# An adaLN attention and expert chain on one core: inverse roots by a polynomial, TensorE's early sums placed behind the chain's steps, three score rows and one value unit given to GpSimd

## The chip, the cores and the metric

The kernel runs on one core of a Trainium2 chip. TensorE (PE in the profile; its weight loads are PEld) multiplies matrices, VectorE (DVE) and ScalarE (ACT) work on rows of elements, GpSimd (POOL) does elementwise work beside them, and SyncE (SP) issues the transfers. The metric is the device time of one execution in microseconds (us); lower is better. Of three runs the kernel before took 590.24 us in the median.

## The reference, cut to what matters

Eight batches of 256 tokens with 128 features pass through two residual layers.

```
x = x + attn(cond(x))                    # layer 1: cond = 9 gated experts (silu(h Wg) * (h Wu)) Wd,
                                         # attn = retention (decayed linear attention), 16 heads of 8
x = x + ffn(cond2(x))                    # layer 2: cond2 = masked softmax pooling over the tokens
# in attn:  ln = (ret - mu) / jnp.sqrt(var + LN_EPS) * ln_gamma + ln_beta;  out = (ln * G) @ Wo + bo
# in ffn, per token t: attention over the 8 batches (T is the batch axis there)
scores = jnp.einsum('tbhd,sbhd->bhts', q, k) * scale
ctx    = jnp.einsum('bhts,sbhd->tbhd', softmax(scores), v)
h   = layernorm(x + ctx @ out_w.T + out_b)              # 1 / sqrt(var + 1e-5)
out = the one of 8 gelu experts that the router's top two name (the larger index)
y   = layernorm(h + out)                                # 1 / sqrt(var + 1e-5)
```

So an inverse square root is taken once for each batch in layer 1, and twice for each of the four groups of tokens in layer 2.

## The kernel before, in words

**Stages.** Batch 0 of the expert layer runs alone, then a loop runs batches 1 to 7: TensorE computes the experts of batch b in 18 units, and between the units it does the steps of the *chain* of batch b-1 (retention, its norm, the pooling of layer 2, the projection to q, k and v). After the loop the chain of the last batch runs by itself ("the last batch"). What is left of layer 2 then runs in four *groups*; group g has half of the tokens (j = g // 2) and four of the batches (rows t = 0 to 3 of the group). Group 0's attention over seven batches is taken early, inside the last chain, and merged with the last batch (`merge_last`). Then come, for each group, scores, softmax, values (one *value unit* for each of the four rows), output projection, layer norm, router, experts and second layer norm. TensorE's order in this part is written out by hand, with `BETWEEN` naming what stands between two experts; fillers (`keep_busy`, matmuls that nobody reads) stand where it would wait.

**The inverse root.** `guess` makes h = -(x + eps)/2 and a first g from the bits of h, in two VectorE steps; `newton` makes three steps (a = h g, c = a g, g = (c + 1.5) g) and is called three times. Each step waits for the one before (`stepper`). In layer 1 `rstd_begin` does the guess and one Newton round, one `hidden_values` of the next batch follows, and `rstd_end` does the other two rounds and two products `diag`; TensorE spreads `diag` by a matmul (L1707). In the last batch ScalarE makes `diag` (L791). In layer 2 `row_norm` calls `rsqrt_half` for the first norm of each group and for the second norm of groups 0 to 2; `finish_last` calls it for the last one.

**TensorE's early sums.** In the last batch VectorE makes group 0's products of seven batches (`old_values`, one unit for each row), and TensorE adds each unit's seven blocks into `acc` by seven matmuls with the identity (`old_sums(t, a, z)`: unit t, blocks a to z, line L1759; a matmul in fp32 stands as two in the trace). These sums stand among the chain's steps on TensorE's queue; `merge_last` waits for the last of them (`old_ready`).

**Scores and values.** A job (j, side, b, a, n) makes n rows of scores. GpSimd does the jobs of `POOL_SCORES` in their order, VectorE two of the last batch (`scores` behind `merge_last`). GpSimd then waits for group 0's onehot, multiplies and adds `hn` of group 0 (`scale_h(0)`), and does `values(2)`. In group 1 VectorE makes four units of value products from shares that lie in PSUM (`r0`): the units of `TURNED_SUMS` (0, 1 and 2) are summed over their 8 blocks by TensorE (`turn_value`, L1826), unit 3 by VectorE's reduce (L1186) and then turned by TensorE (`turn_values(1)`, L1840). In groups 2 and 3 GpSimd has three and two of the four units (`POOL_VALUES`).

## Time and profile before

| what | value |
|---|---|
| runs of the kernel before | 590.24 us median of 3 (589.57 to 590.73) |
| the profiled execution | 587.19 us, of which the span from first to last instruction is 585.4 us |
| mean granted TensorE clock | 0.991 of 2.4 GHz |
| busy in the span | PE 553.4, DVE 468.6, ACT 282.4, POOL 258.4 us |
| chain that ended last | PE 61%, DVE 19%, issue 11%, POOL 5% |
| expert loop with the chains of batches 0 to 6 | about 60 to 430 us |
| last batch and merge | about 430 to 470 us |
| groups 0 to 3 | about 470 to 585 us |

The rows below are quoted as the trace gives them. A row of the timeline has the start, the time taken, the engine, the line of the kernel, the operation, what it writes from what it reads, and how many instructions are merged in it; in brackets stands the idle time of the engine in front of it and what ended that. A start is in microseconds from the span's start.

### The profile page before, as it was taken

Reading aid. Unit: us, or ns where it says so; the run is one execution under the profiler, and the core shown is the slowest. Engines: PE = TensorE matmul, PEld = TensorE weight load, DVE = VectorE, ACT = ScalarE, POOL = GpSimd, SP = SyncE. Lnnn points to the kernel's source line nnn. Section 1 sums busy time; section 2 is a strip of 40 time slices with the busy share of each in tenths; the row PEclk is TensorE's granted clock in tenths of the full one; section 3 lists DMA queues with packets and bytes.
Section 4 is the critical chain, followed back from the end, with each engine's and each line's share of the span. In section 5 each row is a group of like instructions: output and inputs, shape, how many; then the busy total and the mean of one; then the engine's idle time right before and its main releaser. Section 6 shows DMA issues by size and latency. Waiting matters only on the chain.

```text
span 585.4 us, 11155 instructions
## 1 busy us (share of the span) xinstructions
PE 553.4 (95%) x3906; PEld 497.6 (85%) x3906; DVE 468.6 (80%) x904; ACT 282.4 (48%) x527; POOL 258.4 (44%) x238
## 2 busy tenths in 40 slices
PE   9899999999999999999999999999989999997994
PEld 8889898989998998999888988988966868775763
DVE  3797978788898879888888988798878798757575
ACT  6676355635554644555364435534623142652341
POOL 2755304041424413371626264435579733884122
PEclk9999999999999999999999999999999999998998
DMA  8910000100100110011011001203550000000001
GB/s 297 371 57 1 1 2 20 45 1 27 54 0 0 36 63 0 18 40 59 0 54 70 10 0 54 90 0 107 170 204 7 1 1 1 0 2 1 0 20 54
DMA packets 16585, 28.33 MB, mean 48 GB/s; under 512 B 1434, under 2 KB 11050, under 8 KB 16562
## 3 DMA queue, kind: packets, MB, share of 16 engines
q1 hardware_dynamic: 16562, 28.04, 14.0%
q8 instruction: 12, 0.20, 0.1%
q14 instruction: 11, 0.09, 0.0%
HBM read 22.40 MB, written 5.64 MB: 48 GB/s over the span
## 4 chain that ended last, share of the span: by engine, by line
PE 61%; DVE 19%; issue 11%; POOL 5%; DMA 1%; ACT 1%; DVEq 1%; SPq 0%; POOLq 0%; ACTq 0%
PE pu L308 5%; PE pu L310 5%; PE pu L309 5%; PE pg L308 4%; POOL state L538 4%; DVE state L1061 4%; PE pg L310 4%; PE pg L309 4%; PE acc L308 3%; DVE h_lo L1016 3%; PE acc L309 3%; PE acc L310 3%; PE r L1912 3%; PE acc L1912 3%; PE pu L1904 2%
## 5 line engine op out<-in xcount | busy, mean ns | idle before, releaser
L1031 DVE SCALAR_TENSOR_TENSOR hidden<-hidden,coef,pu 128x512 f32<-128x512 f32 x144 | 106.0, 740 | 60.0 <-PE pu L310 34.5
L827 ACT ACTIVATE hidden<-pg 128x512 f32<-128x512 f32 x144 | 85.3, 598 | 118.1 <-PE pg L310 109.7
L1016 DVE TENSOR_TENSOR h_lo<-hidden,h_hi 128x512 fp32r<-128x512 f32 x134 | 127.6, 954 | 0.9
L538 POOL TENSOR_TENSOR state<-state,qT 128x512 f32<-128x512 f32 x31 | 42.4, 1368 | 131.0 <-DVE state L1061 131.0
L742 ACT ACTIVATE h_hi<-hidden 128x512 fp32r<-128x512 f32 x120 | 75.2, 627 | 42.5 <-DVE hidden L1031 42.5
L308 PE MATMUL pg<-x_hi,w_hi 128*128 (+1 forms) x270 | 81.2, 301 | 0.0
L308 PE MATMUL acc<-h_hi,w_hi 128*128 128x256 f32 x268 | 78.9, 295 | 2.4 <-DVE h_lo L1016 2.4
L308 PE MATMUL pu<-x_hi,w_hi 128*128 (+1 forms) x270 | 77.9, 288 | 0.5 <-DVE hidden L1031 0.5
L309 PE MATMUL pu<-x_lo,w_hi 128*128 (+1 forms) x270 | 76.3, 283 | 0.0
L310 PE MATMUL pu<-x_hi,w_lo 128*128 (+1 forms) x270 | 76.3, 283 | 0.0
L310 PE MATMUL pg<-x_hi,w_lo 128*128 (+1 forms) x270 | 76.3, 282 | 0.0
L309 PE MATMUL pg<-x_lo,w_hi 128*128 (+1 forms) x270 | 76.2, 282 | 0.0
L309 PE MATMUL acc<-h_lo,w_hi 128*128 128x256 f32 x268 | 75.8, 283 | 0.0
L310 PE MATMUL acc<-h_hi,w_lo 128*128 128x256 f32 x268 | 75.7, 282 | 0.0
L308 PEld LDWEIGHTS acc<-h_hi,w_hi 128*128 128x128 f32 x268 | 51.3, 191 | 3.7 <-DVE h_lo L1016 3.2
L308 PEld LDWEIGHTS pg<-x_hi,w_hi 128*128 128x128 f32 x270 | 51.4, 190 | 2.6 <-issue 2.3
L308 PEld LDWEIGHTS pu<-x_hi,w_hi 128*128 128x128 f32 x270 | 51.7, 191 | 1.1 <-DVE hidden L1031 0.9
L309 PEld LDWEIGHTS pu<-x_lo,w_hi 128*128 128x128 f32 x270 | 51.7, 192 | 0.2
L310 PEld LDWEIGHTS pu<-x_hi,w_lo 128*128 128x128 f32 x270 | 51.7, 192 | 0.0
L309 PEld LDWEIGHTS acc<-h_lo,w_hi 128*128 128x128 f32 x268 | 51.3, 192 | 0.4
L309 PEld LDWEIGHTS pg<-x_lo,w_hi 128*128 128x128 f32 x270 | 51.4, 191 | 0.3
L310 PEld LDWEIGHTS pg<-x_hi,w_lo 128*128 128x128 f32 x270 | 51.4, 190 | 0.0
(302 smaller groups left out, 1258.4 us busy)
## 6 DMA issues: line engine op xcount, KB each, us to landing
qkvp_scratch<-stage SPq DMA_DIRECT2D x7, 512.0 KB, 2.6
att<-qkvp_scratch SPq DMA_DIRECT2D x2, 1536.0 KB, 7.1
w_raw_third<-experts SPq DMA_DIRECT2D x2, 768.0 KB, 6.6
w_raw_fourth<-experts SPq DMA_DIRECT2D x2, 768.0 KB, 6.7
w_raw<-experts SPq DMA_DIRECT2D x2, 768.0 KB, 6.4
kq<-qkvp_scratch SPq DMA_DIRECT2D x2, 768.0 KB, 4.9
kq<-qkvp_scratch SPq DMA_DIRECT2D x2, 640.0 KB, 4.2
x_sb<-xT SPq DMA_DIRECT2D x9, 128.0 KB, 2.9
```

Of the source, the lines that this page charges most:

```text
L308: pe.matmul(dst, l_hi, m_hi, start=start, stop=False)
L309: pe.matmul(dst, l_hi, m_lo, start=False, stop=False)
L310: return pe.matmul(dst, l_lo, m_hi, start=False, stop=stop)
L538: nc.gpsimd.tensor_tensor(s, s, qT[:, :].unsqueeze(1).broadcast_to((P, 2, T)), ALU.mult).then_inc(qs_done, 1)
L742: nc.scalar.activation(h_hi[:, s:s + 2 * T], hidden[:, s:s + 2 * T], ACT.Copy).then_inc(hi_done, 1)
L827: nc.scalar.activation(hidden[:, s:s + 2 * T], pg[n % 2][:, :], ACT.Silu).then_inc(silu_done, 1)
L1016: vec.tensor_tensor(h_lo[:, s:s + 2 * T], hidden[:, s:s + 2 * T], h_hi[:, s:s + 2 * T].bitcast(F32), ALU.subtract).then_inc(lo_done, 1)
L1031: vec.scalar_tensor_tensor(out=hidden[:, s:s + 2 * T], in0=hidden[:, s:s + 2 * T], scalar=coef[:, bass.ds(b * NE + n // 2, 1)], in1=pu[n % ...
L1061: vec.tensor_tensor_scan(state[:, m * 512:m * 512 + 512], const[:, K_DECAY:K_DECAY + 512], kv_slot(m, last), 0.0, ALU.mult, ALU.add).then_ ...
L1904: mmul(pu[n % 2][:, :], big_r[0:E, c], ohT_r[0:E, own], start=False, stop=True).then_inc(fpre_ready, 1)
L1912: last = mmul((acc, r0)[g % 2][:, q * P:(q + 1) * P], he[:, at:at + P], w2_sb[:, e * P:(e + 1) * P], start=False, stop=(e == E - 1 and q = ...
```

## The change

1. **Roots.** Newton's three rounds (nine steps) become seven steps: `root_begin` makes a = s h g and c = a g twice, once to SBUF and once to PSUM, and `root_end` evaluates a polynomial of the third degree in c, its running sums in PSUM. `RSTEPS` goes from 11 to 9. In the loop the first five steps stay ahead of `hidden_values`, and four follow instead of six.
2. **Early sums.** Three blocks of unit 2 move from ahead of the transposes of `ex` (n = 15) to behind them, four from ahead of the pooled product (n = 16) to behind it or to the end, and all of unit 3 to behind the q, k, v projection.
3. **Scores.** Job (0, "k", LAST, GT, 3), three score rows of group 1, goes from VectorE to GpSimd, behind a wait for the first step of `merge_last`; `softmax(1)` now waits for six of GpSimd's jobs, before for three.
4. **Values of group 1.** Unit 3 goes to GpSimd (from shares left in SBUF, which VectorE normalises first, `p_pool_done`); unit 2 is summed by VectorE's reduce and no longer by TensorE; GpSimd's `values(1)` takes the place of its wait for the onehot, ahead of `scale_h(0)`.

```diff
-NEWTON = 3
-RSTEPS = 2 + 3 * NEWTON
+RSTEPS = 9
...
+        poly_ret = r2[:, 16:16 + JT], r2[:, 24:24 + JT]
+        poly_now = pg[1][:, 4 * GT:5 * GT], pg[1][:, 6 * GT:7 * GT]
...
-                       (1, "k", LAST, 0, LAST), (1, "q", LAST, 0, B)]
-        SCORES_FOR = [1, 3, len(POOL_SCORES), len(POOL_SCORES)]
+                       (0, "k", LAST, GT, LAST - GT), (1, "k", LAST, 0, LAST), (1, "q", LAST, 0, B)]
+        SCORES_FOR = [1, 6, len(POOL_SCORES), len(POOL_SCORES)]
...
-        POOL_VALUES = [[], [], [1, 2, 3], [1, 3]]
-        TURNED_SUMS = [{}, {0: zf[:, :], 1: kq[:, 0:B * P], 2: ring_dve[:, B * P:2 * B * P]}, {}, {}]
+        POOL_VALUES = [[], [GT - 1], [1, 2, 3], [1, 3]]
+        TURNED_SUMS = [{}, {0: zf[:, :], 1: kq[:, 0:B * P]}, {}, {}]
...
-        BETWEEN = {(0, 0): [("turn_value", 0), ("turn_value", 1), ("turn_value", 2), ("turn_values", 1)],
+        BETWEEN = {(0, 0): [("turn_value", 0), ("turn_value", 1), ("turn_values", 1)],
...
+            pool.wait_ge(merge_step, 1)
             scores()
             scores()
+            scores()
             def values(g):
-                pool.wait_ge(p_done, g)
-                pool.wait_ge(atT_ready, g)
+                if g == 1:
+                    pool.wait_ge(p_pool_done, 1)
+                else:
+                    pool.wait_ge(p_done, g)
+                    pool.wait_ge(atT_ready, g)
...
-            pool.wait_ge(onehot_done, 1)
+            values(1)
             scale_h(0)
...
-            def newton(steps, h, a, c, g, dst):
-                steps(vec.tensor_tensor(a, h, g, ALU.mult))
+            def root_begin(steps, h, a, c, g, poly):
+                q, c_p = poly
+                steps(vec.scalar_tensor_tensor(out=a, in0=h, scalar=ROOT_SCALE, in1=g, op0=ALU.mult, op1=ALU.mult))
                 steps(vec.tensor_tensor(c, a, g, ALU.mult))
-                steps(vec.scalar_tensor_tensor(out=dst, in0=c, scalar=1.5, in1=g, op0=ALU.add, op1=ALU.mult))
+                steps(vec.tensor_tensor(c_p, a, g, ALU.mult))
+            def root_end(steps, a, c, g, poly, dst):
+                q, c_p = poly
+                steps(vec.scalar_tensor_tensor(out=q, in0=c_p, scalar=ROOT[3], in1=c, op0=ALU.add, op1=ALU.mult))
+                steps(vec.scalar_tensor_tensor(out=q, in0=q, scalar=ROOT[2], in1=c, op0=ALU.add, op1=ALU.mult))
+                steps(vec.scalar_tensor_tensor(out=a, in0=q, scalar=ROOT[1], in1=c, op0=ALU.add, op1=ALU.mult))
+                steps(vec.scalar_tensor_tensor(out=dst, in0=a, scalar=ROOT[0], in1=g, op0=ALU.add, op1=ALU.mult))
...
+                of_row = mx.unsqueeze(3).broadcast_to((P, GT, H, B))
+                if g >= 2:
+                    vec.tensor_tensor(by_head, by_head, of_row, ALU.mult).then_inc(p_done, 1)
+                else:
+                    t = GT - 1
+                    vec.tensor_tensor(by_head[:, t:GT], by_head[:, t:GT], of_row[:, t:GT], ALU.mult).then_inc(p_pool_done, 1)
+                    vec.tensor_tensor(r0[:, 0:t * H * B].rearrange("p (t h s) -> p t h s", t=t, s=B), by_head[:, 0:t],
+                                      of_row[:, 0:t], ALU.mult).then_inc(p_done, 1)
...
             merge_last()
-            scores((0, "k", LAST, GT, LAST - GT))
             scores((0, "q", LAST, 0, B))
```

How the instructions move is shown at three places. The first is TensorE in the last batch, from the early sums of unit 1 (`zf`) on; `ex` is the exponential of the pooling, `pT` its transpose. Before:

```order
L1759 MATMUL acc<-zf,ident 128x128 [waits old_prod]
L1759 MATMUL acc<-zf,ident 128x128 x6
L1759 MATMUL acc<-ring_dve,ident 128x128 [waits old_prod]
L1759 MATMUL acc<-ring_dve,ident 128x128 x2
L1732 MATMUL r<-ident,ex 128x128 [waits exp_done]
L1732 MATMUL r<-ident,ex 128x128 x3
L1759 MATMUL acc<-ring_dve,ident 128x128 x4
L1740 MATMUL r<-pT,x2n 128x256 [waits pt_done]
```

In the changed kernel:

```order
L1781 MATMUL acc<-zf,ident 128x128 [waits old_prod]
L1781 MATMUL acc<-zf,ident 128x128 x6
L1753 MATMUL r<-ident,ex 128x128 [waits exp_done]
L1753 MATMUL r<-ident,ex 128x128 x3
L1781 MATMUL acc<-ring_dve,ident 128x128 [waits old_prod]
L1781 MATMUL acc<-ring_dve,ident 128x128 x2
L1761 MATMUL r<-pT,x2n 128x256 [waits pt_done]
```

The three sums of unit 2 that stood ahead of the transposes now stand behind them.

The second place is VectorE in group 1, from the second part of the routing bias (`b_parts`) to the end of the values; `smx` holds the reciprocals, `r` is `r0` in PSUM. Before:

```order
L1442 SCALAR_TENSOR_TENSOR b_parts<-b_hi,const,b_sb 16x128 [waits b2_hi_done,onehot_done]
L1353 TENSOR_REDUCE ssm<-sc 128x64 [waits fexp_done]
L1354 RECIPROCAL smx<-ssm 128x64 [waits norm_step]
L1356 TENSOR_TENSOR r<-sc,smx 128x512 [waits norm_step]
L396 TENSOR_TENSOR zf<-att_116,r 128x1024 [waits sum_dve,atT_ready,p_done]
L396 TENSOR_TENSOR kq<-att_116,r 128x1024
L396 TENSOR_TENSOR ring_dve<-att_116,r 128x1024
L396 TENSOR_TENSOR ring_dve<-att_116,r 128x1024 [waits sum_dve]
L1186 TENSOR_REDUCE atn<-ring_dve 128x128 [waits prod_dve]
```

In the changed kernel:

```order
L1465 SCALAR_TENSOR_TENSOR b_parts<-b_hi,const,b_sb 16x128 [waits b2_hi_done,onehot_done]
L1371 TENSOR_REDUCE ssm<-sc 128x64 [waits fexp_done]
L1372 RECIPROCAL smx<-ssm 128x64 [waits norm_step]
L1378 TENSOR_TENSOR sc<-sc,smx 128x128 [waits norm_step]
L1379 TENSOR_TENSOR r<-sc,smx 128x384
L401 TENSOR_TENSOR zf<-att_116,r 128x1024 [waits sum_dve,atT_ready,p_done]
L401 TENSOR_TENSOR kq<-att_116,r 128x1024
L401 TENSOR_TENSOR ring_dve<-att_116,r 128x1024
L1204 TENSOR_REDUCE atn<-ring_dve 128x128 [waits prod_dve]
```

One of four products is gone, and the normalisation has become two instructions.

The third place is GpSimd from its last score row to the first value unit of group 2. Before:

```order
L614 TENSOR_TENSOR sc<-ring_pool 128x8x16 [waits tree_pool]
L678 TENSOR_TENSOR hn<-hn,row_bc 128x512 [waits hT_ready,onehot_done]
L680 TENSOR_TENSOR hn<-hn,row_bc 128x512 [waits h_step]
L396 TENSOR_TENSOR ring_pool<-att_117,sc 128x1024 [waits score_pool,atT_ready,p_done]
L614 TENSOR_TENSOR ring_pool<-ring_pool 128x512 [waits tree_pool]
```

In the changed kernel:

```order
L619 TENSOR_TENSOR sc<-ring_pool 128x8x16 [waits tree_pool]
L401 TENSOR_TENSOR ring_pool<-att_116,sc 128x1024 [waits score_pool,p_pool_done]
L619 TENSOR_TENSOR ring_pool<-ring_pool 128x512 [waits tree_pool]
L619 TENSOR_TENSOR ring_pool<-ring_pool 128x256 [waits tree_pool]
L619 TENSOR_TENSOR atn<-ring_pool 128x128 [waits tree_pool]
L688 TENSOR_TENSOR hn<-hn,row_bc 128x512 [waits hT_ready]
L690 TENSOR_TENSOR hn<-hn,row_bc 128x512 [waits h_step]
L401 TENSOR_TENSOR ring_pool<-att_117,sc 128x1024 [waits score_pool,sum_pool,atT_ready,p_done]
```

The unit of group 1 (four instructions) stands ahead of `scale_h(0)`, which no longer waits for the onehot.

## Rows read from the trace of the kernel before

**Rows 1.** The page's first part: busy us, share of the span, instructions.

```profile
PE 553.4 (95%) x3906; PEld 497.6 (85%) x3906; DVE 468.6 (80%) x904; ACT 282.4 (48%) x527; POOL 258.4 (44%) x238
```

**Rows 2.** Waits of weight loads, stretches 280:300 and 400:407: us, times, longest.

```profile
PEld r L1707 <- DVE diag L1097: 0.4, 1, 0.4
...
PEld r L1707 <- DVE diag L1097: 0.9, 1, 0.9
```

**Rows 3.** Timeline, last batch: first and last of eleven root steps, TensorE behind.

```profile
443.87 0.16 DVE L1037 TENSOR_SCALAR nw<-r 128x2 f32<-128x2 f32 x1 [0.24 <-PE r L1702]
...
445.81 0.16 DVE L1044 SCALAR_TENSOR_TENSOR nw<-nw,r 128x2 f32<-128x2 f32 x1
...
446.74 0.70 PE L1707 MATMUL r<-diag,ones 128*128 128x256 f32 x2 [0.74 <-ACT diag L791]
```

**Rows 4.** Timeline, last batch: end of the exponentials, TensorE, the copy behind.

```profile
453.05 0.18 ACT L748 ACTIVATION_READ_ACCUMULATOR ex<-mk,mxn 128x1 f32 x1
...
453.23 0.83 PE L1759 MATMUL acc<-ring_dve,ident 128*128 128x128 f32 x6
453.90 0.60 PE L1732 MATMUL r<-ident,ex 128*128 128x128 f32 x4
...
454.54 0.69 DVE L1300 COPY pT<-r 128x512 f32<-128x512 f32 x1 [1.09 <-PE r L1732]
```

**Rows 5.** Timeline, merge of the last batch up to group 0's output.

```profile
456.04 2.34 POOL L647 TENSOR_TENSOR w_lo<-w_raw,w_hi 128x1024 fp32r<-128x1024 f32 x1
...
458.85 0.69 DVE L1230 TENSOR_TENSOR kq<-att 128x512 f32<-128x512 f32 x1
...
464.86 0.55 DVE L371 TENSOR_TENSOR ring_dve<-att,r 128x384 f32<-128x384 f32 x1
...
466.62 1.16 PE L1849 MATMUL pg<-projw,ctxT 128*128 128x128 f32 x8
...
468.30 0.68 DVE L1433 TENSOR_TENSOR hn<-pg,att 128x512 f32<-128x512 f32 x1
```

**Rows 6.** Timeline, TensorE, first expert of group 0.

```profile
476.99 0.47 PE L308 MATMUL pu<-hT_hi,w_hi 128*128 128x512 f32 x1 [1.05 <-DVE hT_lo L1450]
```

**Rows 7.** Timeline, from group 0's onehot to the turned values of group 1.

```profile
479.98 1.47 DVE L1442 SCALAR_TENSOR_TENSOR b_parts<-b_hi,const,b_sb 16x128 fp32r<-16x128 f32 x1
480.03 1.29 POOL L678 TENSOR_TENSOR hn<-hn,row_bc 128x512 f32<-128x512 f32 x1 [8.75 <-DVE onehot L1482]
...
483.40 1.22 DVE L396 TENSOR_TENSOR zf<-att,r 128x1024 f32<-128x1024 f32 x1
483.44 1.16 PE L1912 MATMUL acc<-w_sb,he 128*128 128x128 f32 x8
484.77 2.02 PE L1826 MATMUL pg<-ident,zf 128*128 128x128 f32 x16 [0.17 <-DVE zf L396]
...
488.05 1.93 DVE L1186 TENSOR_REDUCE atn<-ring_dve 128x128 f32<-128x1024 f32 x1
490.20 0.27 PE L1840 MATMUL pg<-ident,atn 128*128 128x128 f32 x1
```

**Rows 8.** Timeline, GpSimd's value units of group 2 and VectorE beside them.

```profile
491.97 2.13 POOL L396 TENSOR_TENSOR ring_pool<-att,sc 128x1024 f32<-128x1024 f32 x1 [9.30 <-DVE sc L1356]
492.72 0.69 DVE L1433 TENSOR_TENSOR hn<-pg,att 128x512 f32<-128x512 f32 x1 [0.83 <-PE pg L1849]
496.88 2.13 POOL L396 TENSOR_TENSOR ring_pool<-att,sc 128x1024 f32<-128x1024 f32 x1
497.91 1.65 DVE L1347 TENSOR_TENSOR sc<-sc,smx 128x512 f32<-128x512 f32 x1
```

**Rows 9.** Timeline, TensorE turns the values of group 3.

```profile
537.41 1.09 PE L1840 MATMUL pg<-ident,atn 128*128 128x128 f32 x4 [2.41 <-issue]
```

**Rows 10.** Stretch by windows: us; busy PE, PEld, DVE, ACT, POOL; clock, DMA.

```profile
537.40:543.90 6.50, 6.49 (x25) 5.32 (x25) 0.51 (x1) 1.28 (x2) 0.00 (x0) 0.50 0.01 3
```

**Rows 11.** Timeline, VectorE takes the last experts' sum.

```profile
576.66 0.69 DVE L1501 TENSOR_TENSOR zf<-r,hn 128x512 f32<-128x512 f32 x1 [3.66 <-PE r L1912]
```

More of the change, by code:

```diff
@@ L40 @@
 MAGIC_HALF = MAGIC - float(1 << 22) - float(1 << 30)
+ROOT_SCALE = 1.4470966240805725
+ROOT = (2.4630224386167185, 4.544472744745854, 5.65648950153789, 3.723003771313137)
 WQ, WK, WV, WGATE = range(0, 4 * P, P)
@@ L278, in build @@
             sem(n) for n in ("soft_step", "norm_step", "fexp_done", "p_done"))
+        p_pool_done = sem("p_pool_done")
         atT_ready, ctx_done, proj_ready, y_done = sem("atT_ready"), sem("ctx_done"), sem("proj_ready"), sem("y_done")
@@ L368, in score_products @@
             in0, in1 = att3(j)[:, a:a + n, other:other + P], att3(j)[:, b, own:own + P]
-            if j == 0 and b == LAST:
+            if done is prod_dve and b == LAST:
                 in1 = own_row[:, own:own + P]
@@ L388, in shares_of @@
         def shares_of(g, i):
-            if g == 1:
+            if g == 1 and i not in POOL_VALUES[g]:
                 return r0[:, i * H * B:(i + 1) * H * B].rearrange("p (h s) -> p s h", s=B)
@@ L1086, in rstd_begin @@
                 guess(st, h, g_ret, r2[:, 0:JT], RET_EPS)
-                newton(st, h, a, c, g_ret, g_ret)
+                root_begin(st, h, a, c, g_ret, poly_ret)
             def rstd_end(pb, last):
@@ L1092, in rstd_end @@
                 st = stepper(rstd_step, pb * (RSTEPS + JT) + 5)
-                for k in range(1, NEWTON):
-                    newton(st, h, a, c, g_ret, g if k == NEWTON - 1 else g_ret)
+                root_end(st, a, c, g_ret, poly_ret, g)
                 if not last:
@@ L1354, in softmax_norm @@
                 st(vec.reciprocal(mx, sm))
-                to = by_head if g >= 2 else r0[:, :].rearrange("p (t h s) -> p t h s", t=GT, s=B)
-                vec.tensor_tensor(to, by_head, mx.unsqueeze(3).broadcast_to((P, GT, H, B)),
-                                  ALU.mult).then_inc(p_done, 1)
+                of_row = mx.unsqueeze(3).broadcast_to((P, GT, H, B))
[6 more added lines that the diff above has]
+                                      of_row[:, 0:t], ALU.mult).then_inc(p_done, 1)
             def values(g, units=None):
@@ L1387, in rsqrt_half @@
                 guess(steps, h, g_now, src, eps)
-                for _ in range(NEWTON):
-                    newton(steps, h, a, c, g_now, g_now)
+                root_begin(steps, h, a, c, g_now, poly_now)
+                root_end(steps, a, c, g_now, poly_now, g_now)
                 return g_now
@@ L1415, in row_norm @@
                                          op1=ALU.mult).then_inc(done, 1)
-                norm_steps[0] = base + 2 + 3 * NEWTON
+                norm_steps[0] = base + RSTEPS
                 dve.wait_ge(done, before + 2)
@@ L1727, in chain @@
                         old_sums(1, 0, LAST)
-                        old_sums(2, 0, 3)
                     pe.wait_ge(exp_done, JT * pb + JT)
@@ L1736, in chain @@
                     if isinstance(pb, int):
-                        old_sums(2, 3, LAST)
+                        old_sums(2, 0, 3)
                     pe.wait_ge(pt_done, b)
@@ L1744, in chain @@
                     if isinstance(pb, int):
-                        old_sums(3, 0, 2)
+                        old_sums(2, 3, 5)
                     pe.wait_ge(plT_done, b)
@@ L1751, in chain @@
                     if isinstance(pb, int):
-                        old_sums(3, 2, LAST).then_inc(old_ready, 1)
+                        old_sums(2, 5, LAST)
+                        old_sums(3, 0, LAST).then_inc(old_ready, 1)
             def old_sums(t, a, z):
```

## The prediction

> **What bounds the kernel now.** The page's first part comes first: TensorE is busy 553.4 of 585.4 us, VectorE 80%, GpSimd 44% [rows 1]. So time is won where TensorE waits, where it does work that another engine can take, and at the end, where it has finished. The waits by engine say where it waits in the loop: in the chain's step L1707 TensorE's weight load stands still for VectorE's `diag` in three of the loop's seven passes, for 0.4 us in the first of them and 0.9 in the last; in the other four it doesn't [rows 2]. The timeline then shows the last batch as a relay of short steps in which every delay is passed on: eleven root steps, `diag`, the spread [rows 3]; exponentials, transposes, copy [rows 4]; merge, projection, `hn` [rows 5]. In group 1 TensorE itself is the bound: from 484.77 to 490.20 it only turns and sums values [rows 7]. At 537.41 it has waited 2.41 us for group 3's values, and the granted clock of the next stretch is 0.50, the lower of its two levels (1.2 of 2.4 GHz) [rows 9, 10]. At 576.66 VectorE takes over, and the last root runs with nothing beside it [rows 11].
>
> **The change part by part.** *Roots.* From the first to the last of eleven steps pass 1.94 us, ten intervals of 0.194 [rows 3]; two steps less are 0.39 us. The trace has no step that reads and writes PSUM on so few columns. The nearest row is a step that writes SBUF from SBUF and PSUM, 0.16 [rows 3], so I take 0.194 again. If each of the seven new steps took 0.06 more, the 0.39 would be gone; so a root saves between 0 and 0.39. Where it counts: in the three passes that wait, since neither 0.9 nor 0.4 is less than 0.39: 3 x 0.39 = 1.17 us. VectorE and everything it feeds moves with it, so nothing behind it gives it back unless operations meet GpSimd's differently. The bounds are 0 and 7 x 0.39 = 2.7; four passes show no such wait, so the third of the seven is taken. In the last batch it counts fully (TensorE waits 0.74 there [rows 3]), in group 0's norm and in the last root too. In groups 1 to 3 the other norms lie beside TensorE's experts and are costed at nothing; were that cover gone, 0.39 each.
>
> *Early sums.* The exponentials end at 453.05 + 0.18 = 453.23. TensorE then does three sums (six instructions) that take until 453.90 before it may transpose [rows 4]. VectorE has waited 1.09 for those transposes. Behind the sums of unit 1 the transposes now start about 0.05 after the exponentials, 453.28: a gain of 0.62. The moved sums fill the waits behind; the last of them (nine, eighteen instructions of 0.83 / 6 = 0.14 us, 2.5 us) must be in `acc` before the merge's product. Between `kq`, the merge's first step [rows 5], and that product stand ten more steps of VectorE, and behind the sums TensorE has only fillers, so I cost them at nothing; were they late, each 0.14.
>
> *Merge.* With 0.39 + 0.62 the step `kq` would start at 457.84, before at 458.85. But GpSimd's `w_lo` runs from 456.04 to 458.38 [rows 5], and `w_lo` isn't moved by the roots. What two such operations do to each other is seen at 497.91: VectorE's `sc - smx`, both operands in SBUF, takes 1.65 instead of 0.69 and ends 0.55 after GpSimd's product (496.88 + 2.13 = 499.01) [rows 8]. So it waited for GpSimd's instruction. The `hn` of group 1 at 492.72, with one operand in PSUM, takes its 0.69 beside the same kind of product. `kq` then ends at 458.38 + 0.55 = 458.93 instead of 459.54: 0.61 of the 1.01 is left.
>
> *Scores.* VectorE reaches group 0's `hn` at 468.30 without a wait, while the projection was ready at 466.62 + 1.16 = 467.78 [rows 5]. Without the product of 0.55 and its reduce (taken as long, the same 384 elements) VectorE comes 1.1 earlier and the projection decides: 467.83 - 0.61 = 467.22, a gain of 1.08. On GpSimd the three rows cost at most what a value unit does, 4.9 us (491.97 to 496.88 [rows 8]), and at least their share of it, 3/8, 1.8; I take 2.4. It starts at about 459, and GpSimd's last two jobs then end at about 471, 9 us ahead of its next work [rows 7]. With group 0's root the gain up to the onehot is 1.08 + 0.39 = 1.47: it comes at 478.5. TensorE's fillers don't bind, since it waits 1.05 for `hT_lo` behind them [rows 6].
>
> *Group 1.* The 16-row `b_parts` takes 1.47 at 479.98, because GpSimd's `scale_h(0)`, released by the same onehot, holds until 480.03 + 1.29 = 481.32 [rows 7]. With GpSimd waiting for `p_pool_done` instead it is free: at least 0.13, what is left of it after 481.32, at most the 0.55 of 384 columns [rows 5]; I take 0.3, 1.15 less. VectorE's first product (483.40) comes to 480.8, its result to 482.0. TensorE gets there only when its first expert is done. 48 matmuls of values take 490.20 - 484.77 = 5.43, 0.113 us each; at that pace the expert's eight from 483.44 on are issued by 484.35, and 1.47 less is 482.9. From then on it has 32 matmuls and not 48, 3.6 us: 486.5 [rows 7]. Unit 2 on VectorE: product until 484.3, reduce of 1.93 until 486.25. Unit 3 on GpSimd: from about 480.75, behind the second half of the normalisation, 4.9 us, so 485.65. Both are in time, VectorE by only 0.3. The values are turned from 486.5 on, by two transposes and not one (0.1 more): 486.6 against 490.20, with 0.05 for a semaphore TensorE is ahead by **3.55 us** (this includes the 1.47). Up to group 3's wait, which begins at 535.0, it is TensorE's own rows that follow each other, so it keeps this.
>
> Giving a unit to GpSimd is dear by itself: 4.9 us [rows 8] against 1.22 + 1.93 = 3.15 on VectorE [rows 7]. The Trainium skill (GPSIMD Engine Reference, section 4.1 "Engine selection") speaks against it: elementwise work belongs on VectorE, GpSimd being about twice as slow with two inputs. By that rule the unit is a loss of 1.75 us where its end is waited for; by these rows GpSimd stands idle for 8.75 us at that place, and its end isn't waited for.
>
> Group 3's wait of 2.41 and the clock behind it hang on TensorE's own earlier steps; they move along unchanged. The last root gives 0.39.
>
> **Sum:** 1.17 + 3.55 + 0.39 = 5.11 us. The profiled execution took 587.19 (span 585.4 and 1.8 around it): 582.1. That execution lies 3.05 below the median of the runs; I carry the difference over: 590.24 - 5.11 = **585.1 us**. Its own range is 584.0 to 586.2: the loop's gain from 0.4 to 1.6, group 1 within 0.5.
>
> **The rivals.** *GpSimd gets the ports first.* When the first half of group 1's normalisation is written, GpSimd's product may start before VectorE's second half. VectorE's half then comes 2.13 us later, its unit 2 ends at about 488.4 and not 486.25, TensorE turns at 488.45 and 1.9 us are lost: 587.0. For it: both want the operands within 0.1 us, and such a loss is in rows 8. Against it: VectorE's second instruction follows without a semaphore, GpSimd's needs one. The Trainium skill (SBUF — State Buffer, section "SBUF: two separate sides") gives the pair of ports for a whole instruction to whichever starts first, so by it the starting order alone decides; what rows 8 show agrees. Chance 0.10.
>
> *The roots give nothing,* because steps on PSUM are 0.06 slower: 1.17, 0.39 in the last batch, 0.39 in group 0 and 0.39 at the end are gone, 585.1 + 2.3 = 587.4. Against it: the old steps read PSUM too, at 0.16 [rows 3]. Chance 0.07.
>
> *Group 3's wait closes.* If VectorE's products there meet GpSimd's one instruction (1.27 us) earlier, the wait of 2.41 shrinks to 1.1, and the clock may stay at 2.4 GHz. 6.5 us at half the clock [rows 10] are 3.25 us of lost work: 585.1 - 1.3 - 3.25 = 580.6. Chance 0.10.
>
> *Slower: TensorE waits for GpSimd's unit of group 1.* `turn_values(1)` now waits for `sum_pool`. Each microsecond that the unit ends after 486.5 is paid in full, and if the wait grows to about the 2.4 us of group 3, the clock falls too, 3.25 more. From a unit that ends at 489.0, 3.3 later than I have it, the kernel is slower: 585.1 + 2.5 + 3.25 = 590.9. For it: four dependent GpSimd instructions that can each be held by VectorE. Against it: VectorE's operations in that time read PSUM, and the 0.69 at 492.72, beside a GpSimd product, wasn't held [rows 8]. Chance 0.04.
>
> *The change does little:* the loop's and group 1's gains are taken back by other meetings on the ports, 589.5 to 591. Chance 0.04.
>
> **How the numbers follow.** The forecast as summed has 0.65. 0.2% of the time, 1.2 us, is about what a measurement of this kernel can tell from no change. Faster: the forecast, the first three rivals, less a little for what I haven't seen, 0.90; within 0.2%: 0.04; slower: 0.06. The range takes in the forecast, the first two rivals (587.0, 587.4) and part of the third (a shorter wait with the clock as before, 583.8): 582.0 to 587.7, which leaves out the rest of the third and the last two, under 0.2.
>
> **What the profile will show.** Root steps: nine in a row 0.19 apart; L1707's waits 0.39 shorter in three passes. Transposes of `ex` within 0.1 of the exponentials' end. `kq` stretched to about 1.1 behind `w_lo`. `hn` of group 0 directly behind the projection. `b_parts` at 0.3. Turned sums of 16 matmuls twice, then the transposes without a wait; GpSimd's unit done about 1 us ahead. The wait of 2.4 and one stretch at 0.50 as before. I am wrong if VectorE's 384-column half of the normalisation takes over 1 us, if `turn_values(1)` waits, or if the stretch at half the clock is gone or there are two.

## The result, and the profile after

| | before | after | forecast |
|---|---|---|---|
| median, us | 590.33 (589.57 to 590.73, 4 runs) | 581.72 (579.53 to 582.11, 4 runs) | 585.1 (582.0 to 587.7) |
| ratio to before, 95% interval | | 0.985 (0.982 to 0.988) | 0.991 |
| profiled execution | 587.19, span 585.4 | 582.11, span 580.3 | 582.1 |

The change made the kernel faster by 8.6 us, and the forecast, 5.1, lies outside the measured interval. The profiled executions differ by 5.08 us, almost exactly what the forecast says; but that agreement is chance: the following rows show that the time lies elsewhere than forecast.

The page's first part of the changed kernel ([rows 1] before): TensorE's busy time hardly moves, VectorE's falls by 12 us, GpSimd's grows by 8.

```profile
PE 552.8 (95%) x3891; PEld 498.4 (86%) x3891; DVE 456.6 (79%) x870; ACT 282.3 (49%) x527; POOL 266.3 (46%) x246
```

To see where time went, I cut both executions at two instructions that both have: the first gather of the loop's first chain, and the first gather of the last batch. First, the timeline of the kernel before at these two:

```profile
73.13 0.70 PE L1660 MATMUL r<-state,gather_w 128*128 128x256 f32 x2 [0.81 <-POOL state L538]
...
437.14 0.70 PE L1660 MATMUL r<-state,gather_w 128*128 128x256 f32 x2 [0.46 <-POOL state L538]
```

The same of the changed kernel, and between them the two waits for `diag` that are left ([rows 2] before):

```profile
75.00 0.70 PE L1682 MATMUL r<-state,gather_w 128*128 128x256 f32 x2 [0.81 <-POOL state L543]
...
349.17 0.70 PE L1729 MATMUL r<-diag,ones 128*128 128x256 f32 x2 [0.33 <-DVE diag L1115]
...
404.94 0.70 PE L1729 MATMUL r<-diag,ones 128*128 128x256 f32 x2 [0.31 <-DVE diag L1115]
...
435.86 0.48 PE L1682 MATMUL r<-state,gather_w 128*128 128x256 f32 x1 [0.51 <-POOL state L543]
```

The changed kernel begins 1.87 us later and is 3.15 us shorter from there to the last batch (360.86 against 364.01). Neither number is one of the forecast's. The later begin goes with TensorE's pace in the first microseconds. Timeline of before:

```profile
5.68 0.28 PE L1597 MATMUL pg<-x_lo,w_hi 128*128 128x256 f32 x1
5.80 0.28 PE L1596 MATMUL pg<-x_hi,w_hi 128*128 128x256 f32 x1
```

and of the changed kernel, where this goes on until 10.2:

```profile
6.14 0.41 PE L1619 MATMUL pg<-x_lo,w_hi 128*128 128x256 f32 x1
6.35 0.41 PE L1618 MATMUL pg<-x_hi,w_hi 128*128 128x256 f32 x1
```

Matmuls of the same shape come 0.12 apart in the one and 0.21 in the other, on code that the change doesn't touch. The last batch went as the forecast has it. Its timeline in the changed kernel ([rows 4, 5] before):

```profile
451.33 0.19 ACT L758 ACTIVATION_READ_ACCUMULATOR ex<-mk,mxn 128x1 f32 x1
451.57 0.14 PEld L1753 LDWEIGHTS r<-ident,ex 128*128 128x128 f32 x1
...
454.66 2.35 POOL L652 TENSOR_TENSOR w_lo<-w_raw,w_hi 128x1024 fp32r<-128x1024 f32 x1
...
456.58 0.99 DVE L1248 TENSOR_TENSOR kq<-att 128x512 f32<-128x512 f32 x1
...
465.85 0.69 DVE L1456 TENSOR_TENSOR hn<-pg,att 128x512 f32<-128x512 f32 x1 [0.49 <-PE pg L1871]
...
477.18 0.34 DVE L1465 SCALAR_TENSOR_TENSOR b_parts<-b_hi,const,b_sb 16x128 fp32r<-16x128 f32 x1
```

The transposes of `ex` begin 0.05 behind the exponentials. `kq` is stretched to 0.99 and ends 0.56 behind GpSimd's `w_lo`. Counted from the last batch's first gather, `kq` ends 0.69 earlier than before (forecast 0.61), `hn` comes 1.17 earlier (1.08), `b_parts` 1.52 (1.47), and it takes 0.34 (0.30). Group 1 follows ([rows 7] before):

```profile
479.11 2.39 POOL L401 TENSOR_TENSOR ring_pool<-att,sc 128x1024 f32<-128x1024 f32 x1 [9.68 <-DVE sc L1378]
...
483.06 1.95 DVE L1204 TENSOR_REDUCE atn<-ring_dve 128x128 f32<-128x1024 f32 x1
...
483.74 0.46 POOL L619 TENSOR_TENSOR atn<-ring_pool 128x128 f32<-128x128 f32 x1
...
485.04 1.95 PE L1848 MATMUL pg<-ident,kq 128*128 128x128 f32 x16
486.83 0.38 PE L1862 MATMUL pg<-ident,atn 128*128 128x128 f32 x2
```

VectorE's unit ends at 485.01 and GpSimd's at 484.20, so TensorE turns them without a wait. But counted from the last batch's gather TensorE is only 2.09 ahead here, not 3.55. The windows of this execution show why (stretch, its us, busy time and count of PE, PEld, DVE, ACT, POOL, granted clock, DMA; [rows 9, 10] before):

```profile
474.60:478.00 3.40, 3.40 (x10) 2.63 (x9) 3.16 (x10) 0.88 (x2) 0.00 (x0) 0.50 0.00 0
478.00:534.00 56.00, 53.07 (x323) 40.55 (x321) 39.52 (x86) 24.45 (x39) 43.67 (x35) 1.00 0.00 1
536.10:539.40 3.30, 3.30 (x17) 3.30 (x16) 0.07 (x1) 0.43 (x1) 0.00 (x0) 0.50 0.02 5
```

The one stretch of 6.8 us at 1.2 GHz behind group 3's wait has become two of 3.4 us: one behind TensorE's wait of 0.98 for `hT_lo` (before it had waited there 1.05 and the clock stayed), one behind group 3's wait, which is still 2.30. From group 3's values to the end the changed kernel takes 46.26, the one before 47.99: 1.73 less, where the forecast had 0.39. So the question for the experiments was which of this belongs to the change, and which to the execution.

### The profile page after: what moved, and what is told of

It reads as the page before. It is cut to its first block, busy times and chain, and to the rows that moved or that the text cites. A ratio compares the mean times of both kernels' runs of the same rounds, so it can differ in the third digit from the quotient of the medians.

```text
span 580.3 us, 11087 instructions
## 1 busy us (share of the span) xinstructions
PE 552.8 (95%) x3891; PEld 498.4 (86%) x3891; DVE 456.6 (79%) x870; ACT 282.3 (49%) x527; POOL 266.3 (46%) x246
## 4 chain that ended last, share of the span: by engine, by line
PE 68%; DVE 15%; issue 9%; POOL 5%; ACT 1%; DMA 1%; DVEq 1%; POOLq 0%; ACTq 0%
PE pu L313 5%; PE pu L315 5%; PE pu L314 5%; PE pg L313 4%; POOL state L543 4%; PE acc L313 4%; PE pg L315 4%; PE pg L314 4%; PE acc L314 4%; PE acc L315 4%; DVE state L1080 4%; DVE h_lo L1026 3%; PE acc L1934 3%; PE r L1934 3%; PE pu L1926 2%
## 5 line engine op out<-in xcount | busy, mean ns | idle before, releaser
L1026 DVE TENSOR_TENSOR h_lo<-hidden,h_hi 128x512 fp32r<-128x512 f32 x134 | 124.4, 930 | 0.9
```

What stands on the lines that cost most here:

```text
L1026: vec.tensor_tensor(h_lo[:, s:s + 2 * T], hidden[:, s:s + 2 * T], h_hi[:, s:s + 2 * T].bitcast(F32), ALU.subtract).then_inc(lo_done, 1)
```

## The experiments

All are the changed kernel with one edit, or the kernel before where that is said. Each of the three groups (1 to 4, 5 to 8, 9 to 12) ran on one chip of its own, with the kernel before beside it. The changed kernel as it is ran in the first group alone; runs 5 to 7 are therefore compared with it by parts of the profiles, and their medians by the ratio to the kernel before.

**1 and 2. Both kernels as they are,** five rounds each.

> The kernel before, unchanged. Asked is where the 3.05 us lie by which its profiled execution (587.19) was under its median (590.24), a difference that the prediction carried over to the changed kernel. Theory A (the executions differ in TensorE's pace, not the kernels): the profiled execution of before was a lucky one. Its TensorE matmuls of 128x256 come 0.12 us apart from 5.5 us on, those of the changed kernel's profiled execution come 0.21 apart until 10.2 and its first gather wait begins 1.87 later. So the new profiled execution begins its first gather at 75.0 and not at 73.1 if it takes 589 to 591, and its loop's passes are as in the rows shown (53.3, 52.9, 53.0, 53.0, 54.3, 55.5). Rival B (the 3 us lie in the loop): the first gather begins at 73.1 again, and an execution of 590 has loop passes that are longer by some 3 us in sum. Rival C: it is outside the span, and the span is 585.4 again. All expect a ratio of 1.000.

Measured: the kernel before had 589.08 and 588.67 us in the median (12 and 24 executions, from 586.56 to 591.77), and a mean granted clock from 0.980 to 0.991. Its new profile begins the first gather at 73.46 and takes 362.36 to the last batch, so an execution of 588.8 needs neither the late begin of A nor B's longer loop. What it has is three stretches at the lower level of the clock, by windows:

```profile
476.20:479.50 3.30, 3.30 (x9) 2.56 (x8) 3.06 (x8) 0.77 (x2) 0.79 (x1) 0.50 0.00 0
...
534.20:544.30 10.10, 8.38 (x33) 6.83 (x32) 3.73 (x4) 1.60 (x3) 0.00 (x0) 0.50 0.01 2
...
561.50:564.80 3.30, 3.30 (x12) 2.55 (x12) 2.99 (x19) 1.45 (x3) 1.66 (x2) 0.50 0.02 5
```

They lie behind the wait for `hT_lo`, around group 3's and behind a wait of 0.68 for the turned onehot of group 3. Theory A holds in that the executions differ in TensorE's pace, but the late begin that it expected didn't come: the start is only one of two places. The span is 587.0, so the time isn't outside it either, as rival C had it.

> The changed kernel, unchanged, to have its time and its profile beside the others on one chip. Theory A (start and half-clock stretches differ from execution to execution): its first gather begins at 73 to 75 and its stretches at half the clock are two of 3.4 us, or one, at the waits of 0.98 and 2.30 us; the time is 579.5 to 582.1, the ratio 0.985. Rival B (the changed kernel always starts at the slow pace and always has two stretches): the first gather begins at 75.0, two stretches, 581.7 within 0.3.

Measured: 582.22 (579.83 to 582.67, 6 executions), ratio 0.988 (0.985 to 0.991), clock 0.991 to 0.994. On this chip the change is worth 6.45 us (588.67 - 582.22), less than the 8.6 of the first comparison. The profile begins at 75.04 again, and its last batch at 436.76; it has one stretch at the lower clock, 6.8 us behind group 3's wait, and none at `hT_lo`:

```profile
533.00:539.40 6.40, 5.92 (x21) 4.76 (x22) 0.98 (x2) 1.28 (x2) 0.00 (x0) 0.50 0.01 3
```

So the changed kernel too has different stretches in different executions: B is wrong, A holds.

**3. Newton's steps again.**

```diff
-                root_begin(steps, h, a, c, g_now, poly_now)
-                root_end(steps, a, c, g_now, poly_now, g_now)
+                for _ in range(NEWTON):
+                    newton(steps, h, a, c, g_now, g_now)
```

(and the same in `rstd_begin` and `rstd_end`.)

> The changed kernel with Newton's nine steps for the inverse root, as before. Theory A (the terms of the prediction): three passes of the loop 0.39 longer each, 0.39 at the last root, 0.39 in the last batch of which the meeting with GpSimd's instruction hides none now, 0.39 in group 0's norm: 1.17 + 0.39 in the loop and at the end, up to 0.8 more between: 1.6 to 2.4 slower than the changed kernel. Rival B (the roots are worth more in the loop: the profiled executions lose 3.15 us between the first gather and that of the last batch, and with it a wait of 0.68 for the pooled product's operand and 0.97 of the wait for the last hidden values): the loop is 3.1 longer, 3.5 to 4.3 in all. Rival C: nothing (the steps with their sums in PSUM are slower), under 0.5.

Measured: 583.63, 1.4 above the changed kernel on that chip; its loop takes 362.20. That is the kernel before's 362.36 and not 364.01: B falls, and only some 1.3 of the 3.15 of the two first profiles were the roots'. The 1.4 are a little under theory A's 1.6 to 2.4; by the profiles it is 1.3 in the loop, 0.76 up to group 3's values and 0.38 behind them (47.79 against run 2's 47.41), 2.4 in all.

**4. Group 1's values as before.**

```diff
-        POOL_VALUES = [[], [GT - 1], [1, 2, 3], [1, 3]]
-        TURNED_SUMS = [{}, {0: zf[:, :], 1: kq[:, 0:B * P]}, {}, {}]
+        POOL_VALUES = [[], [], [1, 2, 3], [1, 3]]
+        TURNED_SUMS = [{}, {0: zf[:, :], 1: kq[:, 0:B * P], 2: ring_dve[:, 0:B * P]}, {}, {}]
```

(and one normalisation, GpSimd's `scale_h(0)` behind the onehot.)

> The changed kernel with group 1's values as before: four units by VectorE, three of them summed by TensorE, GpSimd waits for the onehot and multiplies hn first; the third unit's products lie in the other half of their buffer. Theory A (TensorE is the bound in group 1): 16 more matmuls of 0.113 make 1.8, the 16-row routing bias is held again by GpSimd's product, which TensorE does not wait for: 1.8 to 2.3 slower than the changed kernel, and group 3's wait begins so much later. Rival B (the wait of 2.3 us in group 3 swallows it, as what ends last there is VectorE's own work, which comes no later): under 0.5. Rival C (the full 3.55 of the prediction hangs on this part alone): 3.5.

Measured: 584.38 (581.17 to 588.67), 2.2 above the changed kernel, with a clock from 0.980 to 0.994. `b_parts` takes 1.47 again. From the last batch's gather to group 3's turned values it takes 98.79 where the changed kernel without a stretch on the way (run 2) takes 96.73: 2.06, theory A.

**5. The early sums where they were.**

```diff
                         old_sums(1, 0, LAST)
+                        old_sums(2, 0, 3)
                     pe.wait_ge(exp_done, JT * pb + JT)
```

(and the other two moves undone.)

> The changed kernel with TensorE's early sums where they stood before (three blocks of unit 2 ahead of the transposes, and so on). Theory A (the term of the prediction): the transposes come 0.62 later, the merge's first step with them; that step is stretched from 0.69 to 0.99 in the changed kernel because it meets GpSimd's instruction, and behind that instruction's end it would take its 0.69, so 0.3 us slower than the changed kernel. Rival B: the whole 0.62 or more, because the sums hold up other steps too. Rival C: nothing, because TensorE's fillers behind decide.

Measured: 581.48 (580.78 to 583.46), ratio 0.990 (0.987 to 0.993). Timeline:

```profile
454.24 2.35 POOL L652 TENSOR_TENSOR w_lo<-w_raw,w_hi 128x1024 fp32r<-128x1024 f32 x1
...
456.66 0.69 DVE L1248 TENSOR_TENSOR kq<-att 128x512 f32<-128x512 f32 x1
```

`kq` begins 0.37 later from the last batch's gather than in the changed kernel, but now takes 0.69 and not 0.99, so it ends only 0.07 later, and group 3's values are turned as early as ever (96.69 from the gather, 96.73 in run 2). By itself this part gives nothing: what it gains is waited for at GpSimd's instruction. Rival C's result, by another mechanism.

**6. The three score rows on VectorE again.**

```diff
             merge_last()
+            scores((0, "k", LAST, GT, LAST - GT))
             scores((0, "q", LAST, 0, B))
```

> The changed kernel with the three score rows of group 1 on VectorE again. Theory A (the term of the prediction): group 0's output, its norm and its onehot come 1.1 us later and TensorE's first expert of group 0 with them: 1.1 slower than the changed kernel. Rival B: the fillers and the half clock behind the wait of 0.98 decide when TensorE turns the onehot (478.6, although the onehot is there at 477.1), so most of it is hidden: 0 to 0.5.

Measured: 579.98 (578.24 to 582.69), ratio 0.987 (0.983 to 0.990) where run 2 has 0.988: not slower at all. Timeline:

```profile
463.18 0.55 DVE L1202 TENSOR_REDUCE sc<-ring_dve 128x48 f32<-128x384 f32 x1
...
466.03 0.68 DVE L1454 TENSOR_TENSOR hn<-pg,att 128x512 f32<-128x512 f32 x1
```

From the last batch's gather `hn` comes 0.45 later than in the changed kernel, since there VectorE waits 0.49 for the projection, and group 3's values 0.34 later (97.07 against 96.73). Three of its six executions have a mean clock of 0.996, which one in ten of the changed kernel has: a difference of 0.34 is hidden by that. Neither theory's 1.1 nor its sign can be read from the median; the rows are nearest to B.

**7 and 8. Fillers in the waits.** In 7, nine matmuls that nobody reads in group 3's wait; in 8 four more in the wait for `hT_lo` and two in each wait for a turned onehot.

```diff
                     pe.wait_ge(ctx_done, g)
+                if g == 3:
+                    keep_busy(9, pg[0])
                 pe.wait_ge(sum_dve, sums_until[g])
...
             router(0)
+            keep_busy(4)
             pe.wait_ge(w1_lo_done, 1)
```

> The changed kernel with nine fillers of 128x512 (0.22 us each at 2.4 GHz) in TensorE's wait of 2.30 us for group 3's values, into the bank that the values are then turned into. Theory A (the stretches at half the clock are set by TensorE's waits, and make the executions of one kernel differ): the granted clock stays 1.00 behind that place; 1.7 us per stretch of 3.4 that is gone, so 1.7 to 3.4 faster than the changed kernel, with a mean clock of 0.994 to 0.997. Rival B (the stretches come from elsewhere): the same time and the same clock as the changed kernel. Rival C (the fillers end after the values are there): up to 0.3 slower.

Measured: 580.06 (578.26 to 581.85), ratio 0.987 (0.984 to 0.990), with a mean clock from 0.989 to 0.996. By windows its profile has a stretch behind the unfilled wait for `hT_lo`, and none behind the filled one:

```profile
473.60:476.90 3.30, 3.30 (x9) 2.52 (x9) 3.06 (x10) 0.81 (x2) 0.00 (x0) 0.50 0.00 0
...
533.00:572.00 39.00, 35.60 (x208) 26.38 (x208) 23.70 (x112) 15.32 (x26) 10.18 (x8) 1.00 0.05 15
```

Group 3's values come no later (98.15 against 98.18 in the changed kernel's first profile, each with one stretch before it), so C is out; from there to the end it takes 44.68 and not 46.26. At this place theory A holds; the mean clock lies in its range in three of six executions, as the other waits are not filled.

> As the kernel before this one, and four more fillers in the wait of 0.98 for the last part of group 0's hidden values and two each in the two waits of 0.68 for the turned onehot of groups 2 and 3. Theory A: no stretch at half the clock but the one at the very end, a mean clock of 0.997 in all executions; two times only, with the slow pace until 10.4 us at the start or without it, some 1.9 apart: 577 and 579. Rival B: stretches at half the clock as before, 579.5 to 582.7.

Measured: 579.68 (578.22 to 580.03), ratio 0.986 (0.983 to 0.989), clock 0.995 or 0.996 in all executions, no stretch at 0.50 in its profile from the last batch to 571 us. Theory A, though not its two separate times of 577 and 579. The Trainium skill (TensorE: Matmul & The Clock Gate, "HAM oscillation — how this bites in real kernels") tells of a kernel whose waits, long ones for transfers, slow TensorE's clock again and again; these runs agree that it is the waits, but here they are of 0.68 to 2.41 us, and the clock falls behind them in some executions and stays in others.

**9 and 10. Both kernels with the same fillers:** the comparison at an equal clock.

> The kernel before with the same fillers in its waits of 1.05, 2.41 and twice 0.68 us as the changed kernel had in the run before, so that neither has a stretch at half the clock but the one at the very end. Theory A (at an equal clock the change is worth the terms of the prediction, and what the runs gave beyond 5.1 us was the clock): a mean clock of 0.995 to 0.997, executions of 583.4 to 585.8, and the changed kernel with fillers faster by 1.35 in the loop + 3.5 up to group 3's values + 0.35 at the last root = 5.2. Rival B (the change is worth 7 us at any clock): faster by 7. Rival C (before's spread is not the clock's): executions from 585 to 591 as without the fillers.

> The changed kernel with fillers in its four waits, again, to be compared on one chip with the kernel before that has the same fillers. Theory A: 578.2 to 580.0 as in its first run, 5.2 less than the kernel before with fillers. Rival B: 7 less.

Measured: 583.74 (582.55 to 585.28, clock 0.994 to 0.997) and 578.53 (578.30 to 578.88, clock 0.995 to 0.997): 5.21 us apart, by the spread of the executions give or take a microsecond. Against the kernel before as it was, 589.48 on that chip, the ratios are 0.991 (0.988 to 0.995) and 0.982 (0.979 to 0.986). By windows neither has a stretch at the lower clock behind group 3's wait; first the kernel before with fillers, then the changed one:

```profile
535.70:577.00 41.30, 36.04 (x210) 26.68 (x210) 26.34 (x131) 15.32 (x26) 10.16 (x8) 1.00 0.07 20
...
531.80:572.00 40.20, 36.04 (x210) 26.68 (x210) 24.64 (x118) 15.31 (x26) 10.16 (x8) 1.00 0.07 20
```

The two timelines, at the two gathers and where group 3's values are turned, the kernel before with fillers first:

```profile
73.29 1.13 PE L1660 MATMUL r<-state,gather_w 128*128 128x256 f32 x4 [0.80 <-POOL state L538]
...
435.42 0.92 PE L1660 MATMUL r<-state,gather_w 128*128 128x256 f32 x3 [0.43 <-POOL state L538]
...
535.75 0.66 PE L1842 MATMUL pg<-ident,atn 128*128 128x128 f32 x4 [0.35 <-DVE atn L1186]
```

The changed kernel with fillers:

```profile
73.38 1.13 PE L1682 MATMUL r<-state,gather_w 128*128 128x256 f32 x4 [0.81 <-POOL state L543]
...
435.11 1.13 PE L1682 MATMUL r<-state,gather_w 128*128 128x256 f32 x4 [0.42 <-POOL state L543]
...
531.85 0.66 PE L1864 MATMUL pg<-ident,atn 128*128 128x128 f32 x4 [0.28 <-DVE atn L1204]
```

From the last batch's gather to group 3's turned values 100.33 against 96.74: 3.59; from there to the end 45.05 against 44.65: 0.40. Both are theory A's to a tenth, and so is the median; B's 7 and C's unchanged spread fall. The loop is only 0.40 shorter in these two profiles, where A had 1.35, because run 10's execution has an extra wait (last section).

**11. Fillers, and group 1's values as before.**

> The changed kernel with fillers in its four waits, and group 1's values as before (four units by VectorE, three summed by TensorE). Theory A (16 matmuls more on the engine that is the bound there): 2.0 slower than the changed kernel with fillers, 580.2 to 582.0, at the same clock, and much less spread than without fillers (581.2 to 588.7). Rival B (its spread without fillers was not the clock's): spread as without fillers.

Measured: 581.99 (579.33 to 582.15), 3.5 above run 10 in the median, but the profiles differ by 2.0 where the values are: 98.75 against 96.74. So A holds for the part. Its five executions still spread over 2.8 us at a clock of 0.995 to 0.997, and the one with a profile is the fastest of them; what makes the others longer isn't known. The start and the loop's extra waits (last section), which fillers don't touch, are candidates.

**12. A third unit of group 3 on GpSimd,** with fillers in the other three waits: a version that should beat both.

```diff
-        POOL_VALUES = [[], [GT - 1], [1, 2, 3], [1, 3]]
+        POOL_VALUES = [[], [GT - 1], [1, 2, 3], [1, 2, 3]]
```

> The changed kernel with fillers in the waits of 0.98 and twice 0.68, and a third value unit of group 3 on GpSimd in place of fillers in the wait of 2.30. GpSimd's third unit ends 4.9 us after its second (519.7 in the changed kernel's profile), at 524.6; VectorE's one unit 3.1 us earlier than its second, at 530.8, and TensorE comes at 531.7. Theory A: no wait there, 2.3 us less than the changed kernel with fillers, so 576 to 577.7. Rival B (GpSimd's instruction holds up VectorE's part of group 2's hidden values, which takes 1.68 at 522.0 already, or GpSimd's own later work comes late): a gain under 1.

Measured: 575.51 (574.56 to 576.33), ratio 0.978 (0.974 to 0.981): 3.02 less than run 10 and 13.97 less than the kernel before on that chip. Theory A, with a little more than its 2.3. Timeline:

```profile
521.47 0.46 POOL L619 TENSOR_TENSOR atn<-ring_pool 128x128 f32<-128x128 f32 x1
...
523.25 1.27 POOL L690 TENSOR_TENSOR hn<-hn,row_bc 128x512 f32<-128x512 f32 x1
523.31 2.29 DVE L401 TENSOR_TENSOR ring_dve<-att,sc 128x1024 f32<-128x1024 f32 x1
...
525.64 1.96 DVE L1204 TENSOR_REDUCE atn<-ring_dve 128x128 f32<-128x1024 f32 x1
...
528.16 0.60 PE L1862 MATMUL pg<-ident,atn 128*128 128x128 f32 x4
```

GpSimd is done with its third unit at 521.93, VectorE with its one at 527.60, and TensorE doesn't wait. After group 1's unit it is the second that pays on the slower engine, because its end isn't waited for there. The Trainium skill (Perfetto Trace Analysis, "Optimizing Scalar/DVE Operations") doubts that work moved between these two engines helps, because they share a port. These runs differ: a meeting is seen (VectorE's product takes 2.29 here beside GpSimd's `hn`, and 1.20 at 530.83 in the changed kernel, where GpSimd does nothing), and the move still gives 2.65 from the last batch's gather to here (94.09 against 96.74).

The profiles in one table, in us: the loop from the first gather to that of the last batch, from there to group 3's turned values, from there to the span's end, and what was at 0.50 in between (not counting the last few us of every execution).

| profile of | loop | to group 3's values | to the end | at 0.50 |
|---|---|---|---|---|
| before | 364.01 | 100.27 | 47.99 | 6.8 behind group 3's wait |
| 1 before again | 362.36 | 101.36 | 49.82 | 3.4, 10.2, 3.4 |
| 9 before + fillers | 362.13 | 100.33 | 45.05 | none |
| after | 360.86 | 98.18 | 46.26 | 3.4 behind `hT_lo`, 3.4 |
| 2 after again | 361.72 | 96.73 | 47.41 | 6.8 behind group 3's wait |
| 3 Newton's steps | 362.20 | 98.94 | 47.79 | 3.4 behind `hT_lo`, 6.8 |
| 4 values undone | 361.00 | 98.79 | 50.75 | 6.8, 6.8 |
| 5 sums undone | 361.01 | 96.69 | 47.54 | 6.8 |
| 6 scores undone | 361.91 | 97.07 | 46.24 | 3.4 |
| 7 one filler place | 361.85 | 98.15 | 44.68 | 3.4 behind `hT_lo` |
| 10 after + fillers | 361.73 | 96.74 | 44.65 | none |
| 8 after + fillers | 361.81 | 96.57 | 44.68 | none |
| 11 values undone + fillers | 360.94 | 98.75 | 44.63 | none |
| 12 third unit + fillers | 360.88 | 94.09 | 44.64 | none |

## Why the prediction was right in its parts and wrong in its number

**The step that failed** is the last of the sum: "That execution lies 3.05 below the median of the runs; I carry the difference over". It treats the difference as a constant of both kernels. It was a property of one execution. The same kernel before took from 585.08 to 591.77 in 59 more executions, with medians of 588.67, 587.01 and 589.48 on three chips, and 50 of the 59 had a mean clock under the 0.991 of the profiled one. The changed kernel's two profiled executions lie 0.39 and 0.45 above their medians (582.11 and 581.72, 582.67 and 582.22). So the term stood at 3.05 and measured -0.4, and that is the whole error of 3.4.

Of the changed kernel's ten executions (579.53 to 582.67) only one has a mean clock under 0.991. Fewer us at the lower clock are a second gain, and the forecast had none of it. How large it is isn't settled. On the chip of runs 9 and 10 the kernel before loses 589.48 - 583.74 = 5.74 us to what fillers take away; the changed kernel wasn't run without them there, and its first 581.72 is 3.19 above 578.53. Taken so, the 8.5 between 590.24 and 581.72 are 0.76 (590.24 was above that chip's median) + 5.74 + 5.21 - 3.19, a sum that comes out by construction. On the one chip where both ran as they are (runs 1 and 2) the difference is 6.45, with an interval that reaches down to 5.2, and 582.22 lies inside the forecast's range. So part of the 8.6 is chance too.

The 5.08 between the first two profiles is luck. By parts the changed kernel is 1.87 later at the start, then 3.15, 2.09 and 1.73 shorter, against forecasts of 0, 1.17, 3.55 and 0.39; only the sum agrees. The step "Group 3's wait of 2.41 and the clock behind it hang on TensorE's own earlier steps; they move along unchanged" was right on the wait (2.30) and wrong on the clock, which differs between executions of one kernel. Two stretches at half the clock were the prediction's own sign of being wrong, and the first profile has two.

The forecast's "own range" is added up wrong: a loop gain of 0.4 to 1.6 and 0.5 either way for group 1 give 584.2 to 586.4.

Why the kernel before falls to the lower level more often than the changed one, whose waits are as long, stays open: run 4, with only the values undone, has it again (0.980 to 0.994), and no run tells which of its waits makes the difference.

**The loop, 1.17.** Without the extra waits of the last section, profiles with Newton's steps (runs 1, 3 and 9) take 362.13 to 362.36, those with the polynomial 360.86 to 361.01 (the first profile and runs 4, 5, 11 and 12): 1.3. The size is right, and the place in part: TensorE's waits for `diag` are 0.33 and 0.31 in two passes and gone in the third, where run 9 has 0.57, 0.75 and 0.23. That is 0.24, 0.44 and 0.23 less, 0.9 together and not 0.39 each. The rest lies in two passes that the prediction took to have no wait: there the weight load waited 0.15 and 0.09, and run 9's third and fourth passes are 0.20 and 0.14 longer than run 12's. The kernel before's own profile had two extra waits on top, 1.65 us, that no root sets.

**Up to group 3, 3.55.** 100.33 against 96.74 and 96.57: 3.6 to 3.8. Right; that the changed kernel's own profile shows 2.09 is one stretch at half the clock. Undone one at a time, the parts give values 2.06 and scores 0.34, sums 0. Run 3, with Newton's steps, takes 98.94 there against 98.18, both with one stretch on the way: 0.76. Together that is 3.2; where the remaining 0.4 come from was not tried. The sums gain nothing by themselves because GpSimd's `w_lo` ends no earlier (run 5); whether they gain something together with the other parts isn't shown.

**The last root, 0.39:** 45.05 against 44.65. Right.

**The rivals.** GpSimd didn't get the ports first (VectorE's half began at 478.95, GpSimd's product at 479.11). The steps on PSUM were no slower: in the last batch 1.57 us from the first to the last of nine, 0.196 apart. Group 3's wait didn't close; where it was filled, the 6.8 us at half the clock behind it were worth 2.8 (47.41 in run 2, 44.65 in run 10), a little under the rival's 3.25. The unit on GpSimd was done 2.6 us before TensorE came, where about 1 was forecast.

## What to carry to other kernels

Compare parts of profiles between two instructions that both kernels have, not whole spans, and never carry the gap between one profiled execution and a median over to another kernel before it is known what it is made of: the granted clock by windows and TensorE's pace at the start take a minute to read. Where a wait of TensorE can't be removed, cover it: fillers in waits of 0.7 to 2.4 us gave 5.7 us in the kernel before and, by the parts of the profiles, 2.75 to 3.05 in the changed one, and group 3's values came no later. And a move to the slower engine is judged by whose end is waited for, not by its price.

## What the runs showed of the hardware that was not expected

**The start.** TensorE's first matmuls came 0.213 apart until 4 to 6 us in most profiles and until 9.4 to 10.4 us in three of fourteen (runs 2 and 5 and the changed kernel's first), and 0.12 apart from then on. The first gather is at 74.6 to 75.0 in those three and at 72.9 to 74.0 in the others, while the profile's windows give 1.00 for the first microseconds in both cases. Pace is read from the starts of equal instructions, not from the column.

**A race that decides a pass.** Six of the fourteen profiles have an extra wait of 0.5 to 1.2 us of TensorE in the loop. In run 10's last pass GpSimd's `kq` starts 0.16 before VectorE's `h_lo`, which then takes 2.21 and ends 0.55 behind it; TensorE waits 1.15 for a later `h_lo`:

```profile
418.53 1.82 POOL L597 TENSOR_TENSOR kq<-kq 128x768 f32<-128x768 f32 x1
418.69 2.21 DVE L1026 TENSOR_TENSOR h_lo<-hidden,h_hi 128x512 fp32r<-128x512 f32 x1
...
426.72 0.39 PE L313 MATMUL acc<-h_hi,w_hi 128*128 128x256 f32 x1 [1.15 <-DVE h_lo L1026]
```

In run 12, with the same code in the loop, VectorE comes first:

```profile
418.24 0.82 DVE L1026 TENSOR_TENSOR h_lo<-hidden,h_hi 128x512 fp32r<-128x512 f32 x1
...
418.59 2.16 POOL L597 TENSOR_TENSOR kq<-kq 128x768 f32<-128x768 f32 x1
...
425.56 0.39 PE L313 MATMUL acc<-h_hi,w_hi 128*128 128x256 f32 x1 [0.22 <-DVE h_lo L1026]
```

The Trainium skill (SBUF — State Buffer, "SBUF: two separate sides") says that whichever of the two starts first holds the shared ports for its whole instruction. The rows agree: GpSimd's instruction takes 1.82 where it starts first and 2.16 where it doesn't. The two loops differ by 0.85 us (361.73 and 360.88); that all of it comes from this one meeting was not tried. But the order goes with the wait in all fourteen profiles. In the last pass `kq` starts first, by 0.16 and 0.17, in run 10 and in the kernel before's own profile, and these two have the long wait (1.15 and 1.19). In the fifth pass `kq` starts before `h_lo`, by 0.07 to 0.24, in five profiles (the kernel before's own and runs 2, 6, 7 and 8), and these five wait 0.51 to 0.68 for the pooled product's operand `pT`. Where `h_lo` starts first, neither wait is there.
